# Edge counts packed three to a number, and two summing passes of half width, in a four-layer graph network

### Which function is being tuned?

```python
# L0: mean of the neighbours, twice
def agg(h): return segment_sum(h[src], dst, n) * inv_deg[:, None]
h1 = relu(agg(x) @ W_neigh1.T + b_neigh1 + x @ W_self1.T + b_self1)
h2 = agg(h1) @ W_neigh2.T + b_neigh2 + h1 @ W_self2.T + b_self2

# L1: four normalised convolutions, widths 128 -> 128 -> 64 -> 128 -> 128
def conv(x, W, b):
    h = x @ W
    agg = segment_sum(h[src] * (dinv[src] * dinv[dst])[:, None], dst, n)
    return agg + h * (dinv * dinv)[:, None] + b
h = relu(conv(x, W1, b1)); h = conv(h, W2, b2)      # W2: 128 x 64
h = relu(conv(h, W3, b3)); h = conv(h, W4, b4)      # W3: 64 x 128
```

### What was edited?

A source column is now one of 1,152 (nine blocks of 128), and the destination's one-hot holds 1, 256 or 65,536 by which third the source lies in; so one f32 sum holds three counts. ScalarE copies the nine blocks out as integers, clears them, and then picks the bytes apart into the fp8 counts. The bucket numbers that TensorE waits by are loaded four at a time. Counts are scanned twice, also for their total. In the second and third convolution only 64 columns of features are summed: the high and the middle part stand side by side in one stationary operand, and the low part fills 64 columns, alternately in the upper and the lower half of the output rows. The halves are added in the product that follows: through a folding matrix for the third convolution, whose W3 moves behind its sum (`widen`).

```diff
 # TensorE, counting
-                        b = pe.value_load(bk_row[0:1, bass.ds(i * RING + u, 1)], min_val=0, max_val=BUCKETS - 1)
-                        pe.wait_ge(S("count_zeroed"), b + 1)
+                        if c == 0:
+                            _, buckets = nc.values_load_multi_w_load_instructions(
+                                bk_row[0:1, bass.ds(i * RING + u, CRING)], engines=(mybir.EngineType.PE,), min_val=0,
+                                max_val=BUCKETS - 1)
+                        pe.wait_ge(S("count_zeroed"), buckets[c] + 1)
                         pe.wait_ge(S("count_ready"), i * RING + (u + 1))
-                        for k in range(BUCKETS):
-                            last = pe.matmul(ps[:, k * P:(k + 1) * P], src_hot[:, c * NP + k * P:c * NP + (k + 1) * P],
+                        for k in range(CBLOCKS):
+                            last = pe.matmul(packed_sum[:, k * P:(k + 1) * P],
+                                             src_hot[:, c * CW + k * P:c * CW + (k + 1) * P],
                                              dst_hot[:, c * P:(c + 1) * P], start=False, stop=False,
                                              skip_group_check=True)
 # VectorE, counting
-                    vec.tensor_scalar(src_hot[:, c * NP:(c + 1) * NP], node_iota16,
-                                      src_f[:, bass.ds(i * RING + u, 1)], None, ALU.is_equal)
-                    vec.tensor_scalar(dst_hot[:, c * P:(c + 1) * P], iota[:], dloc[:, bass.ds(i * RING + u, 1)], None,
-                                      ALU.is_equal).then_inc(S("count_ready"), 1)
+                    vec.tensor_scalar(src_hot[:, c * CW:(c + 1) * CW], node_iota16,
+                                      src_col[:, bass.ds(i * RING + u, 1)], None, ALU.is_equal)
+                    vec.tensor_scalar(dst_hot[:, c * P:(c + 1) * P], node_iota16[:, 0:P],
+                                      dloc[:, bass.ds(i * RING + u, 1)], src_weight[:, bass.ds(i * RING + u, 1)],
+                                      ALU.is_equal, ALU.mult).then_inc(S("count_ready"), 1)
 # ScalarE, at the end of a bucket
-                nc.scalar.activation(column, acc.rearrange("p (s d) -> p s d", d=P), ACT.Copy,
-                                     saturate=True).then_inc(S("count_copied"), 1)
-                nc.scalar.activation(acc, acc, ACT.Copy, scale=0.0).then_inc(S("count_zeroed"), 1)
+                nc.scalar.copy(packed[b % 2], packed_sum).then_inc(S("count_copied"), 1)
+                nc.scalar.activation(packed_sum, packed_sum, ACT.Copy, scale=0.0).then_inc(S("count_zeroed"), 1)
+                unpack(b)
...
+            def unpack(b):
+                column = counts[:, :, b * P:(b + 1) * P]
+                digits = packed[b % 2].bitcast(U8).rearrange("p (k d four) -> p four k d", four=4, d=P)
+                for g in range(CDIGITS):
+                    k = min(CBLOCKS, BUCKETS - g * CBLOCKS)
+                    nc.scalar.activation(column[:, g * CBLOCKS:g * CBLOCKS + k, :], digits[:, g, 0:k, :], ACT.Copy,
+                                         saturate=True).then_inc(S("count_copied"), 1)
+                ...
+                nc.scalar.activation(junk, column, ACT.Identity,
+                                     accum_out=over[:, BUCKETS + b:BUCKETS + b + 1]).then_inc(S("over_seen"), 1)
+                ...
+                nc.scalar.activation(junk, column, ACT.Relu, bias=small[:, 1:2],
+                                     accum_out=over[:, b:b + 1]).then_inc(S("over_seen"), 1)
 # TensorE, the sums of passes 3 and 4 (of 0 to 5)
+                    if n in NARROW:
+                        pe.wait_ge(S("high_part"), pass_done(n))
+                        pe.wait_ge(S("middle_part"), n + 1)
+                        for k in range(BUCKETS):
+                            for a, b in CHUNKS:
+                                product(0, k, a, b)
+                        pe.wait_ge(S("low_part"), n + 1)
+                        for c, (a, b) in enumerate(CHUNKS):
+                            for k in range(BUCKETS):
+                                half = k % 2 * H2
+                                pe.matmul(ps[half:half + H2, a:b], parts16[2][:, k * P:k * P + H2], counts[:, k, a:b],
+                                          start=False, stop=False, skip_group_check=True)
+                            finish(c)
+                        return
...
+            def widen(c):
+                pe.wait_ge(S("agg_conv"), conv_chunk(2, c))
+                a, b = CHUNKS[c]
+                pe.matmul(ps[:, a:b], w["gcn2"], G[2][:, a:b], start=True, stop=True).then_inc(S("wide_ps"), 1)
```

More of the change, by code:

```diff
@@ L30 @@
 F8 = mybir.dt.float8e4
+U8 = mybir.dt.uint8
 ALU = mybir.AluOpType
@@ L71 @@
 CRING = 4
+CBLOCKS = 9
+CDIGITS = 3
+CBASE = 256
+CW = CBLOCKS * P
+assert CBLOCKS * CDIGITS >= BUCKETS
 MOST = 15
+OVER_WEIGHT = 8
 CSPLIT = NP // 2
 PASSES = 6
+NARROW = (3, 4)
+H2 = 64
 COUNTS = BUCKETS * NP // 4
@@ L145, in gnn_kernel @@
         small = sb("small", [P, 48])
-        over = gat[:, 0:BUCKETS + 1]
+        over = gat[:, 0:2 * BUCKETS + 3]
         quad_tile = gat[0:1, 4 * BUCKETS:4 * BUCKETS + ITEMS_RUN // GROUP].bitcast(I32)
@@ L170, in gnn_kernel, with cut @@
         tw_d = dram("tw_d", [3, EP])
+        def cut(a, k):
+            return a.rearrange("p (a b) -> p a b", b=k)
         deg_bc, xT, attr_bc = G[0], G[1], G[5]
@@ L177, in gnn_kernel @@
         rest = rings[:, 0:NP]
+        rest_narrow = cut(rings[:, 0:BUCKETS * H2], H2)
+        high_narrow, middle_narrow = (cut(parts16[0], P)[:, :, i * H2:(i + 1) * H2] for i in range(2))
+        low_narrow = cut(parts16[2], P)[:, :, 0:H2]
+        fold = mem[:, 7 * SLOT + 20 * RUN - COUNTS - P:7 * SLOT + 20 * RUN - COUNTS]
+        assert 4 * SLOT + 3 * CSPLIT <= 7 * SLOT + 20 * RUN - COUNTS - P
         counts = mem[:, 7 * SLOT + 20 * RUN - COUNTS:7 * SLOT + 20 * RUN].bitcast(F8) \
@@ L180, in gnn_kernel @@
         assert 4 * SLOT + 3 * CSPLIT <= 7 * SLOT + 20 * RUN - COUNTS
-        src_hot = mem[:, 2 * SLOT:2 * SLOT + CRING * CSPLIT].bitcast(BF16)
+        src_hot = mem[:, 2 * SLOT:2 * SLOT + CRING * CW // 2].bitcast(BF16)
         dst_hot = hot[:, 0:CRING * P // 2].bitcast(BF16)
-        node_iota = G[5]
-        node_iota16 = G[4][:, 0:CSPLIT].bitcast(F16)
-        src_f = G[4][:, CSPLIT:CSPLIT + IPAD]
+        packed = [mem[:, 2 * SLOT + CRING * CW // 2 + i * CW:2 * SLOT + CRING * CW // 2 + (i + 1) * CW].bitcast(I32)
+                  for i in range(2)]
+        packed_sum = ps[:, 0:CW]
         over_junk = G[5][:, 0:CSPLIT].bitcast(BF16)
+        node_iota = G[5][:, 0:CW]
+        at_col = 5 * SLOT - 4 * IPAD - CW // 2
+        node_iota16 = mem[:, at_col:at_col + CW // 2].bitcast(F16)
+        src_f, src_col, src_weight, src_tmp = (mem[:, at_col + CW // 2 + i * IPAD:at_col + CW // 2 + (i + 1) * IPAD]
+                                               for i in range(4))
+        assert 2 * SLOT + CRING * CW // 2 + 2 * CW <= at_col
         tw_ring = big[:, SLOT:SLOT + 2 * ZR * P]
@@ L227, in gnn_kernel @@
         INV, INV2 = float(1 / np.sqrt(MUL)), float(1 / np.sqrt(2 * MUL))
-        def cut(a, k):
-            return a.rearrange("p (a b) -> p a b", b=k)
         zhot_ps = [ps[:, s * 1024:s * 1024 + ZR * P // 2].bitcast(BF16) for s in range(2)]
@@ L359, in _ @@
             load(deg_bc, nodevec_d[1:2, :].to_broadcast([P, NP]), "nodevec_in")
+            load(fold, io["fold"], "x_in")
             for n in range(2, PASSES):
@@ L447, in _ @@
                       allow_small_or_imprecise_dtypes=True).then_inc(S("iotas"), 1)
-            pool.iota(node_iota, [[1, NP]], base=-MID, channel_multiplier=0,
-                      allow_small_or_imprecise_dtypes=True).then_inc(S("node_iota"), 1)
+            pool.iota(node_iota, [[1, CW]], base=0, channel_multiplier=0,
+                      allow_small_or_imprecise_dtypes=True).then_inc(S("iotas"), 1)
             def gather(dst, table, index, sem):
@@ L611, in count_edges @@
             def count_edges():
-                clear()
+                for k in range(CBLOCKS):
+                    pe.matmul(packed_sum[:, k * P:(k + 1) * P], zeros[:], zeros[:], start=True, stop=False,
+                              skip_group_check=True)
                 with pe.Fori(0, TURNS) as i:
@@ L668, in _ @@
             pe.wait_ge(S("over"), 1)
-            pe.matmul(side[:, 0:1], ones[:, 0:P], over[:, BUCKETS:BUCKETS + 1], start=True, stop=True).then_inc(S("over_ps"), 1)
+            pe.matmul(side[:, 0:1], ones[:, 0:P], over[:, 2 * BUCKETS + 2:2 * BUCKETS + 3], start=True,
+                      stop=True).then_inc(S("over_ps"), 1)
             alt = alt_flag(pe)
@@ L689, in conv_rows @@
                 a, b = CHUNKS[c]
+                wt = fold if k == 2 else w[f"gcn{k}"]
+                if k == 2:
+                    pe.wait_ge(S("x_in"), 32)
                 for n in range(a, b, P):
```

(104 more changed lines are left out.)

### What did one profiled run look like?

How to read it: one execution, slowest core, us unless ns; L and a number is a source line. 1 busy time by engine, 2 the same in 40 slices (tenths; PEclk the granted TensorE clock), 3 DMA queues, 4 the chain that set the end, 5 groups by cost and what they waited for, 6 DMA issues and landing times.

```text
span 7925.5 us, 121785 instructions
## 1 busy us (share of the span) xinstructions
PE 4905.2 (62%) x38366; PEld 3805.9 (48%) x38367; DVE 3773.2 (48%) x7105; ACT 1088.7 (14%) x1931; POOL 3494.0 (44%) x3519
## 2 busy tenths in 40 slices
PE   2898988898986777775799830444444540444443
PEld 2888888744544555552466520333333540333332
DVE  4777777503026666665322473222224873222225
ACT  0111111201002333331233210000000210000001
POOL 2000000000006777770355554777773764777773
PEclk9999999999998999997788755555555655555555
DMA  3000000000001111110000011111111001111111
GB/s 46 0 0 0 0 0 0 0 1 9 1 27 51 50 51 50 51 50 12 11 3 3 2 43 46 50 50 50 50 50 25 10 10 51 50 50 49 50 50 29
DMA packets 172094, 223.78 MB, mean 28 GB/s; under 512 B 105469, under 2 KB 126845, under 8 KB 169962
## 3 DMA queue, kind: packets, MB, share of 16 engines
q0 software_dynamic: 113360, 173.97, 9.1%
q1 hardware_dynamic: 58650, 48.65, 2.2%
HBM read 197.71 MB, written 24.65 MB: 28 GB/s over the span
## 4 chain that ended last, share of the span: by engine, by line
PE 39%; POOL 20%; issue 14%; DVE 13%; DMA 10%; ACT 3%; DVEq 2%; POOLq 0%; SPq 0%; ACTq 0%
POOL rings L453 17%; PE ps L623 15%; PE ps L632 8%; DMA rings<-tab,idx_ring 8%; PE ps L596 5%; PE ps L805 3%; PE ps L812 3%; PE ps L821 2%; DVE mem L1296 2%; DVE rings L1274 2%; PE ps L531 1%; POOL gat L453 1%; ACT mem L963 1%; ACT ps L966 1%; PE ps L557 1%
## 5 line engine op out<-in xcount | busy, mean ns | idle before, releaser
L453 POOL DMA_INDIRECT rings<-tab,idx_ring x2496 | 2518.0, 1009 | 893.0 <-issue 705.9
L596 PE MATMUL ps<-rings 128*128 128x128 f32 x3328 | 905.0, 446 | 1329.6 <-DVE rings L1274 1316.4
L596 PEld LDWEIGHTS ps<-rings 128*128 128x128 f32 x3328 | 749.8, 326 | 1484.8 <-issue 1484.8
L623 PE MATMUL ps<-rings,mem 128*128 128x128 bf16 x20800 | 1226.7, 224 | 159.1 <-ACT ps L966 142.6
L623 PEld LDWEIGHTS ps<-rings,mem 128*128 128x128 bf16 x20800 | 1213.2, 100 | 172.7 <-issue 153.2
L453 POOL DMA_INDIRECT rings<-asrc,idx_ring x780 | 744.2, 954 | 785.4 <-DVE idx_ring L1554 566.9
L1192 DVE TENSOR_SCALAR mem<-mem 128x3200 bf16<-128x3200 f16 x832 | 876.2, 1053 | 343.9 <-PE ps L623 236.7
L453 POOL DMA_INDIRECT mem<-in_ea_rows,item_i x7 | 6.6, 945 | 2222.2 <-DVEq L1339 2220.4
L1274 DVE TENSOR_TENSOR rings<-rings,mem 128x512 f32<-128x512 f32 x416 | 289.5, 696 | 1106.0 <-DMA rings<-tab,idx_ring 1106.0
L756 PE MATMUL ps<-mem,rings 128*128 128x256 f32 x1664 | 466.5, 429 | 330.8 <-DVE mem L1397 220.3
L632 PE MATMUL ps<-mem 128*128 128x512 fp8e4 (+1 forms) x3150 | 620.2, 359 | 22.5 <-ACT mem L976 13.1
(11 more groups left out here) (277 smaller groups left out, 5552.1 us busy)
## 6 DMA issues: line engine op xcount, KB each, us to landing
rings<-tab,idx_ring POOLq DMA_INDIRECT x2496
mem<-in_ea10T SPq DMA_DIRECT2D x832, 5.0 KB
rings<-asrc,idx_ring POOLq DMA_INDIRECT x780
run<-mem SPq DMA_DIRECT2D x4, 1612.0 KB, 5.2
mem<-seg_d SPq DMA_DIRECT2D x2, 3224.0 KB, 10.2
mem<-nodevec_d SPq DMA_DIRECT2D x3, 1600.0 KB, 6.8
tab<-mem SPq DMA_DIRECT2D x3, 1600.0 KB, 6.2
seg_d<-mem SPq DMA_DIRECT2D x1, 3224.0 KB, 9.1
```

Of the source, the lines that this page charges most:

```text
L453: pool.indirect_dma_start(dst, None, table, bass.IndirectOffsetOnAxis(index, 0)).then_inc(S(sem), 16)
L596: return pe.matmul(ps[:, bass.ds(place, P)], hot[:, u * P:(u + 1) * P], rows[:, u * P:(u + 1) * P], start=False, stop=False, skip_group_ch ...
L623: last = pe.matmul(ps[:, k * P:(k + 1) * P], src_hot[:, c * NP + k * P:c * NP + (k + 1) * P], dst_hot[:, c * P:(c + 1) * P], start=False, ...
```

### What were the times without the change?

| what | value |
|---|---|
| profiled execution, its own time | 7927.31 us |
| its span in the profile | 7925.5 us |
| mean granted TensorE clock | 0.743 |
| TensorE busy | 4905.2 us (62%) |
| VectorE busy | 3773.2 us (48%) |
| GpSimd busy | 3494.0 us (44%) |
| ScalarE busy | 1088.7 us (14%) |
| share of the chain that ended last, counting matmuls (L623) | 15% |
| share of the chain that ended last, summing matmuls (L632) | 8% |

### What was predicted before the run?

Counting was taken as level between TensorE and VectorE, with VectorE binding afterwards. Items 400 + bucket waits 185 - setup and unpacking 12 + sums 60 = 633 us gave 7,279 us; predicted 7,270 us, between 7,190 and 7,385.

### Did it help?

The edit saved 9.6% of the run time.

The changed kernel took 7153.45 us (median of four runs, 7150.30 to 7160.89) against 7913.66 us before (median of four, 7911.38 to 7921.41): a ratio of 0.9039, 95% interval 0.9024 to 0.9055, so 760 us less.

What follows compares the result with a forecast made beforehand.

Steps and rivals of the forecast that it cites:

- the time of an item: Counting: VectorE's item falls from 1.40 us to 0.92 us, so 832 items gain 0.48 us each, 400 us.
- The binding engine after: Counting after the change: VectorE binds with 0.88 to 0.92 us an item, while TensorE's 9 matmuls take 0.5 us.
- The bucket waits: Counting, 25 bucket ends: TensorE's wait falls from 5.95 to about 2.7 us, hidden by VectorE filling ahead; 185 us gained.
- The sums: Two of six summing passes: 350 matmuls in place of 525 each, less split and widening; 60 us gained.
- The overlap of these halves: Narrow summing passes: the two column halves might run at once, making the net gain 85 us in place of 50.
- The setup and the longer unpacking: Around counting: unpacking is off the path except at the last bucket; with the setup it costs 12 us.
- The comparison of 1,152 columns: Counting, VectorE: the shortened wide comparison takes about 0.54 us, down from 1.05 us over 3,200 columns.
- The loss of TensorE's clock: Counting at 57% busy may lose the clock: 9 matmuls take 1.0 us, kernel about 7,370 us; chance 3 in 10.
- The strongest way to a slower end: Counting: waits, register loads and semaphore turns hold an item above 1.75 us, about 7,930 us; slower given 0.02.

### Why was the prediction wrong?

**The cause.** The edges are counted in 832 items: for each, VectorE writes two comparisons into a ring of four places, and TensorE multiplies them. Counting went from 1384.9 to 704.9 us, 680 of the 760 us gained, because TensorE set the pace of an item, and its share of one fell from 1.395 us (25 matmuls back to back; 355 of them took 19.78 us at the full clock) to 0.72 us (2.87 us for four). The nine matmuls that are left take 0.5 us; what holds an item at 0.72 us is TensorE's sequencer, with one load of bucket numbers for four items. With TensorE's matmuls alone cut to 9 in the kernel before, the kernel took 7597.75 us against 7924.28; with VectorE's comparison alone cut to 1,152 columns it took 7930.34 us, no gain. With the bucket numbers loaded singly the changed kernel took 7345.00 us in place of 7153.45. So the full gain needed all three: fewer matmuls, a shorter comparison (at full width VectorE takes 1.16 us an item), and the grouped loads. The other 92 us came from the sums.

**The step that failed: the time of an item.** The prediction took the 1.40 us between two items as VectorE's own: 1.05 and 0.28 us for the comparisons and 0.15 us "around" them. (These add up to 1.48 us; it is 1.40 because the narrow comparison starts 0.97 us after the wide one.) It called the two engines level. But VectorE takes 1.16 us for an item when nothing holds it, as the kernel before showed with TensorE's matmuls cut to 9; the other 0.24 us was waiting for a free ring place behind TensorE. This wait was carried over as a cost of VectorE's into 0.92 us an item after the change. VectorE needs 0.65 us, and 0.72 us is what TensorE's sequencer allows. The gain on 832 items was put at 400 us; it measured (1.395 - 2.87 / 4) x 832 = 564 us.

**The binding engine after: wrong as well.** The prediction had VectorE bind with TensorE waiting. With VectorE's comparison cut further to 640 columns the changed kernel took 7157.23 us, no less, and the counting 701.4 us against 704.9. TensorE's sequencer spends about 1.6 us on loading four bucket numbers, and about the remaining 1.25 us of each 2.87 us on issuing 36 matmuls and their waits.

**The bucket waits: too much was given.** At a bucket's end TensorE waits while ScalarE copies and clears the sums; 185 us of this waiting and the refilling behind it were to go. What lies beyond the steady pace fell from 1384.9 - 832 x 1.395 = 224 us to 704.9 - 832 x 0.7175 = 108 us, so 116 us went. The wait itself fell from 5.95 to 2.51 us, as forecast, but it was not hidden by VectorE filling ahead, since TensorE, not VectorE, is the one behind; and a stretch at a granted clock of 0.50 still goes with 21 of the 24 waits between buckets (all 24 before the change).

**The sums: 60 us forecast, 92 measured.** Two passes sum 64 columns, the low part alternately in the two halves of the output. The overlap of these halves, which the prediction left mostly out (50 us without it, 85 with it), is real: 2.99 us for 25 matmuls in place of 5.56. A narrow pass took 71.2 us where the same pass took 117.6.

**What held.** The setup and the longer unpacking: 12 us forecast, 4.6 + 3.7 us measured. The comparison of 1,152 columns: 0.54 us forecast, 0.515 measured. The loss of TensorE's clock over the whole stage, to which the prediction gave 3 in 10, did not happen (granted clock 0.93 after, 0.94 before). The strongest way to a slower end was that waits and register loads, which do not shrink, would hold an item above 1.75 us. It was a real mechanism of another size: with single loads an item takes 0.98 us. (By the prediction's own terms 1.75 us would have given about 7,970 us, not the 7,930 it names.)

Put together: 564 in place of 400, 116 in place of 185, 92 in place of 60, and 8 in place of 12 lost give 764 us where 633 were forecast (633 us give 7,279 us; the 7,270 that was put down is 9 us below its own sum). The two profiles differ by 773 us, 13 more than the medians, since the profiled execution of the kernel before, at 7927.31 us, was 13.7 us above its median. The last 10 us lie behind the sums, in code that is the same in every kernel here: that part took 5613.2 to 5619.7 us in the three profiles with the old counting and sums, and 5603.7 to 5614.0 us in the four with the new counting. The ranges overlap, so this is spread between executions as far as the profiles can tell.

### What carries over to other kernels?

Where two engines hand buffers to each other in lockstep, both show the same pace, and the small gaps on either may be waiting that no row names; take an engine's own pace from its start-to-start times in a stretch where nothing can hold it, or cut the other engine's work and look. Count the sequencer too: register loads in front of short bursts of matmuls can bind where neither engine's busy time does, and grouping them then pays: 189 of the 680 us in the counting here hung on it (894.3 us with single loads, 704.9 with grouped ones). A releaser named on a gap is a guess when the instruction waits for several things: look when the named work ended (here 1.29 us before the gap did), and if shortening it leaves the gap as it was, it was another.

### What did the runs show of the hardware that was not expected?

- TensorE's sequencer needed about 1.6 us to load and check four numbers for its registers (one load instruction of 0.335 us, the rest register operations and checks). About 1.1 us of it ran beside matmuls already issued; the rest, with 0.2 us up to the next matmul, showed as a gap of 0.7 us. A single number took 0.78 us, and items of 9 matmuls (0.5 us of work) then came 0.98 us apart.
- VectorE's next comparison starts about 0.08 us before the recorded end of the one before: 0.97 us after the start of one of 1.05 us, 0.19 to 0.22 us after one of 0.28 to 0.31 us.
- After a wait of 2.51 us, with another gap of 1.20 us soon behind it, the granted clock fell to 0.50, 1.2 GHz, about 2.7 us after work had resumed (212.61 us), and stayed there for 3.4 us of work (215.3 to 218.7). In the kernel before it fell within the wait of 5.95 us and stayed at 0.50 from about 207.0 to 213.8 us, 3.1 us of it with TensorE at work again. Such a stretch went with all 24 waits between buckets before and with 21 of 24 after, so the shorter wait seldom avoided it.
